# One block for routing and experts: a language-model tower on one core

## The diff under test

The two stages become one function with one block. All loops of both are written out, waits are on constants, and the helper increments are gone. The buffers of the expert part lie in `k.z`, which the routing steps have read by then, and expert weights are first loaded three steps ahead of the end of routing. The slot search starts with three pairs rather than four, gathers run four experts ahead rather than three, and the rings grow to 6 (gathered rows) and 3 (results). Index copies per expert go; indirect transfers read the index arrays directly. The low-bin products read 32 rows each, at alternating row groups, where they read 128 rows of which all but 16 were zero.

```diff
-        stage_d(nc, d, k, out)
-        stage_e(nc, d, k, out)
+        stage_de(nc, d, k, out)
...
+    PAIRS, LEAD, AHEAD = E // 2, 3, 4
+    W_RING, X_RING, Y_RING = 4, 6, 3
...
-            for s in stages:
-                sp.sem_inc(s, CREDIT)
-            for s in rows_stored + out_stored:
-                sp.sem_inc(s, 16)
-            sp.sem_inc(started, 1)
...
+                if s == STEPS - 3:
+                    for e in range(W_RING):
+                        load(e)
+            for e in range(W_RING, E):
+                load(e)
...
+            for q in rows_stored:
+                pool.wait_ge(q, 16 * (STEPS // ROUND))
+                pool.sem_inc(k.pool_waited, 1)
...
+            def gather(s):
+                if s >= E:
+                    return
+                pool.wait_ge(indices_ready, s // 2 + 1)
+                pool.sem_inc(k.pool_waited, 1)
+                if s >= X_RING:
+                    pool.wait_ge(scaled, s - X_RING + 1)
+                    pool.sem_inc(k.pool_waited, 1)
+                for hf in range(HALVES):
+                    nc.gpsimd.indirect_dma_start(ex[s % X_RING][:, hf, :], None, k.token_rows[:, :],
+                                                 bass.IndirectOffsetOnAxis(ap=k.gather_idx[:, s, hf:hf + 1], axis=0),
+                                                 bounds_check=T - 1).then_inc(gathered[s % X_RING], 16)
+
+            def add(s):
+                pool.wait_ge(scaled, s + 1)
+                pool.sem_inc(k.pool_waited, 1)
+                if s > 0:
+                    adds_landed(pool, s - 1)
+                    pool.sem_inc(k.pool_waited, 1)
+                for hf in range(HALVES):
+                    nc.gpsimd.indirect_dma_start(out[:, :], bass.IndirectOffsetOnAxis(ap=k.scatter_idx[:, s, hf:hf + 1], axis=0),
+                                                 ey[s % Y_RING][:, hf, :], None, bounds_check=T + CAP - 1, compute_op=ALU.add
+                                                 ).then_inc(added[s % 2], 16)
+
+            for s in range(AHEAD):
+                gather(s)
...
+            for s in range(E):
+                add(s)
+                gather(s + AHEAD)
...
-            def low_bins(i, c):
-
-                s = ROUND * i + c
-                pe.wait_ge(h_ready, done(s - 1))
-                for t in range(QT):
-                    mm = nc.tensor.matmul(low_ps[:, t // 2, t % 2 * D:(t % 2 + 1) * D], k.idft_low[:, QT * (c % 2) + t, :],
-                                          k.att[:, bass.ds((2 * i + c // 2) * D, D)], start=True, stop=True)
+            def low_bins(s):
+
+                need(pe, h_ready, s - 1)
+                for j in range(2):
+                    for g in range(2):
+                        bins = slice((s % 2 * 2 + g) * 32, (s % 2 * 2 + g + 1) * 32)
+                        mm = nc.tensor.matmul(low_ps[:, g, j * D:(j + 1) * D], k.idft_low[bins, QT * (s % 2) + 2 * g + j, :],
+                                              k.att[bins, s // 2 * D:(s // 2 + 1) * D], start=True, stop=True)
...
+            for q in range(LEAD):
+                columns(q)
+                pick(q)
+            e_turn(0)
+            expand(0)
+            for s in range(E):
+                e_turn(s + 1)
+                contract(s)
+                expand(s + 1)
+                q = s // 2 + LEAD
+                if q < PAIRS:
+                    (columns if s % 2 == 0 else pick)(q)
...
-            def weight_columns(i, c):
-                s, slot, par = ROUND * i + c, c % ROUND, c % 2
-                dve.wait_ge(*seen(gathered, i, c))
-                dve.wait_ge(scaled, done(s - 2))
-                nc.vector.tensor_copy(si[slot][:, :], k.scatter_idx[:, bass.ds(s, 1), :].rearrange("p a h -> p (a h)"))
-                nc.vector.tensor_tensor(wcol[par][:, :], x[slot][:, :, bass.ds(s + D, 1)].rearrange("p h a -> p (h a)"),
-                                        x[slot][:, :, D + E], ALU.mult).then_inc(weights_ready, 1)
-
-            def gather_indices(i, c):
-
-                s, slot = ROUND * i + c, c % ROUND
-                dve.wait_ge(indices_ready, done((ROUND // 2) * i + c // 2))
-                nc.vector.tensor_copy(gi[slot][:, :], k.gather_idx[:, bass.ds(s, 1), :].rearrange("p a h -> p (a h)")
-                                      ).then_inc(gi_ready, 1)
+            def weigh(s):
+                dve.wait_ge(gathered[s % X_RING], 32 * (s // X_RING + 1))
+                need(dve, scaled, s - 2)
+                nc.vector.tensor_tensor(wcol[s % 2], ex[s % X_RING][:, :, D + s], ex[s % X_RING][:, :, D + E], ALU.mult
+                                        ).then_inc(weights_ready, 1)
```

More of the change, by code:

```diff
@@ L958, in _, with stage_de @@
             ch.restart()
-def stage_d(nc, d, k, out):
+def stage_de(nc, d, k, out):
     QT = 4
@@ L968, in stage_d @@
     ROUND = 4
-    ROUNDS = STEPS // ROUND
-    with Stage(nc, "d") as st:
-        consts_set, started = st.sems("consts_set started")
+    PAIRS, LEAD, AHEAD = E // 2, 3, 4
+    W_RING, X_RING, Y_RING = 4, 6, 3
+    with Stage(nc, "de") as st:
+        consts_set = st.sems("consts_set")[0]
         rows_stored = st.sems("rows_stored0 rows_stored1 rows_stored2 rows_stored3")
@@ L1013, in stage_d @@
         gate_ps, up_ps = st.bank("gate"), st.bank("up")
-        block = st.block()
+        w_loaded = st.sems(" ".join(f"w_loaded{i}" for i in range(W_RING)))
+        gathered = st.sems(" ".join(f"gathered{i}" for i in range(X_RING)))
+        added = st.sems("added0 added1")
+        stages = st.sems("indices_ready columns_mm columns_copied bounds_ready tile_found picked compared e_turned e_xT_ready "
+                         "e_gate_mm e_up_mm e_gate_ready e_hidden_ready e_down_mm weights_ready scaled")
@@ new lines, in stage_de, with zpart @@
+        (indices_ready, columns_mm, columns_copied, bounds_ready, tile_found, picked, compared, e_turned, e_xT_ready,
+         e_gate_mm, e_up_mm, e_gate_ready, e_hidden_ready, e_down_mm, weights_ready, scaled) = stages
+        used = [0]
+        def zpart(n):
+            used[0] += n
+            return k.z[:, used[0] - n:used[0]]
+        ew = [zpart(3 * D) for _ in range(W_RING)]
+        ex = [zpart(HALVES * XW).rearrange("p (h n) -> p h n", h=HALVES) for _ in range(X_RING)]
+        ey = [zpart(HALVES * D).rearrange("p (h n) -> p h n", h=HALVES) for _ in range(Y_RING)]
@@ new lines, in stage_de @@
+        exT = [zpart(DH * CAP).rearrange("p (c n) -> p c n", c=DH) for _ in range(2)]
+        egate, ehidden = ([zpart(CAP) for _ in range(2)] for _ in range(2))
+        below = zpart(2 * HALVES * P).rearrange("p (e h n) -> p e h n", e=2, h=HALVES)
+        cts, hot = zpart(P // 2).bitcast(F16), zpart(CAP // 2).bitcast(F16)
+        bounds = zpart(2)
+        wcol = [zpart(HALVES) for _ in range(2)]
+        fine, token, empty = (zpart(2 * HALVES) for _ in range(3))
+        assert used[0] <= 12 * QT * D
@@ L1016, in _, with need, adds_landed @@
+        ex_ps = [x_ps[:, i, :] for i in range(2)]
+        pick_ps, col_ps, down_ps = low_ps, route_ps, count_ps
+        block = st.block()
+        def need(eng, sem, step):
+            if step >= 0:
+                eng.wait_ge(sem, step + 1)
+        def adds_landed(eng, s):
+            if s >= 0:
+                eng.wait_ge(added[s % 2], 32 * (s // 2 + 1))
         @block.sync
         def _(sp):
-            for s in stages:
-                sp.sem_inc(s, CREDIT)
-            for s in rows_stored + out_stored:
-                sp.sem_inc(s, 16)
@@ L1022, in _ @@
-            sp.sem_inc(started, 1)
[L1023 to L1036, removed]
+            def load(e):
+                need(sp, e_down_mm, e - W_RING)
+                sp.dma_start(ew[e % W_RING], d["experts"][e, :, :]).then_inc(w_loaded[e % W_RING], 16)
+            for s in range(STEPS):
+                rows = slice(s * QT * P, (s + 1) * QT * P)
+                sp.wait_ge(rows_ready, s + 1)
+                sp.wait_ge(x_ready, s + 1)
+                sp.dma_start(k.token_rows[rows, :].rearrange("(t p) n -> p t n", p=P), x[s % ROUND][:, :, :]
+                             ).then_inc(rows_stored[s % ROUND], 16)
+                sp.wait_ge(out_ready, s + 1)
+                sp.dma_start(out[rows, :].rearrange("(t p) n -> p t n", p=P), res[s % 2][:, :, :]
+                             ).then_inc(out_stored[s % 2], 16)
+                if s == STEPS - 3:
+                    for e in range(W_RING):
+                        load(e)
@@ L1070, in _ @@
             norm_factors(1)
-            ch.restart()
-            with pool.Fori(0, ROUNDS - 1) as i:
-                for c in range(ROUND):
-                    s = ROUND * i + c
+            for s in range(STEPS):
+                if s + 2 < STEPS:
                     norm_factors(s + 2)
[L1076 to L1082, removed]
@@ L1152, in count, with columns @@
                 mm.then_inc(counts_mm, 1)
-            def body(i, c, left=STEPS):
```

(192 more changed lines are left out.)

377 lines of the change are left out of this document (77 added, 300 removed).

## The computation

```python
x = layernorm(h)                                   # 8192 tokens x 256
scores = sigmoid(x @ gate_weight.T)                # 64 experts, 8 groups
topk_idx, topk_w = route(scores)                   # 4 best groups, then 8 experts
topk_w = topk_w / (topk_w.sum(-1) + 1e-20) * 2.5
xe = rows of x by expert, at most CAP = 256 each
ye = (silu(xe @ w1.T) * (xe @ w3.T)) @ w2.T        # per expert, 256 -> 128 -> 256
out = segment_sum(ye * weight, token)              # scatter-add to tokens
shared = (silu(x @ shared_gate.T) * (x @ shared_up.T)) @ shared_down.T
return h + out + shared
```

## Where the time went without the edit

| | us |
|---|---|
| median of 3 runs | 1177.69 (1177.34 to 1180.5) |
| the profiled execution | 1182.86 |
| its span | 1180.9 |
| TensorE busy | 930.0 (79%) |
| VectorE busy | 698.7 (59%) |
| GpSimd busy | 525.1 (44%) |
| routing stage in the span | 471.5 to 718 |
| expert stage in the span | 722.8 to the end |

### One profiled run, no edit

One profiled execution on the slowest core, in us unless ns is written; L12 is line 12 of the kernel. 1 busy time (PEld: TensorE's weight loads), 2 busy tenths in 40 slices (PEclk: granted clock), 3 DMA queues, 4 the chain that ended last, 5 costly groups with the idle time before them and its releaser, 6 DMA issues. The chain is left out here.

```text
span 1180.9 us, 18843 instructions
## 1 busy us (share of the span) xinstructions
PE 930.0 (79%) x5376; PEld 739.4 (63%) x5376; DVE 698.7 (59%) x2304; ACT 506.6 (43%) x1245; POOL 525.1 (44%) x469
## 2 busy tenths in 40 slices
PE   5997599999889997699999992866666666676651
PEld 4887456666478885588888871645445454564541
DVE  6776488999557775488888876433433334333310
ACT  4112456666445653367767661322222222232220
POOL 2120845555000000122222213677778778777783
PEclk9899599999999999799999996888988879778886
DMA  6111453333010000012222225677777777877763
GB/s 208 37 44 62 110 185 99 88 101 90 1 31 0 0 1 1 10 68 95 81 81 80 81 81 163 128 153 141 157 138 141 155 140 147 147 147 152 144 133 38
DMA packets 66225, 113.96 MB, mean 96 GB/s; under 512 B 8256, under 2 KB 45760, under 8 KB 66176
## 3 DMA queue, kind: packets, MB, share of 16 engines
q0 software_dynamic: 29776, 55.07, 26.0%
q1 hardware_dynamic: 36400, 58.30, 15.0%
HBM read 73.10 MB, written 40.24 MB: 96 GB/s over the span
## 5 line engine op out<-in xcount | busy, mean ns | idle before, releaser
L1506 POOL DMA_INDIRECT out_rows<-e_y,e_si x128 | 204.4, 1597 | 63.7 <-issue 46.4
L1492 POOL DMA_INDIRECT e_x<-token_rows,e_gi x128 | 137.8, 1077 | 50.3 <-issue 50.0
L1557 PE MATMUL e_ps_x<-const,e_x 128*128 128x128 f32 x256 | 49.7, 325 | 137.9 <-DMA e_x<-token_rows,e_gi 137.9
L678 DVE SCALAR_TENSOR_TENSOR b_conv<-b_high,bw_dw,b_conv 128x232 f32<-128x232 f32 x384 | 144.9, 454 | 13.8 <-ACT b_conv L601 13.8
L489 POOL DMA_INDIRECT b_rows<-code_table,idx x64 | 100.2, 1566 | 76.8 <-PE b_ps_back L554 60.4
L1557 PEld LDWEIGHTS e_ps_x<-const,e_x 128*128 128x128 f32 x256 | 32.5, 160 | 160.8 <-DMA e_x<-token_rows,e_gi 127.7
L1616 ACT ACTIVATE e_xT<-e_ps_x 128x512 f32<-128x512 f32 x64 | 38.2, 597 | 192.0 <-PE e_ps_x L1557 192.0
L1714 DVE TENSOR_TENSOR e_hidden<-e_ps_up,e_gate 128x256 f32<-128x256 f32 x64 | 27.2, 424 | 129.6 <-PE e_ps_up L1568 77.4
L1632 ACT ACTIVATE e_y<-e_ps_down,e_wcol 128x256 f32<-128x256 f32 x128 | 53.6, 470 | 101.8 <-DMA out_rows<-e_y,e_si 71.9
L1577 PE MATMUL e_ps_down<-e_w,e_hidden 128*128 128x256 f32 x256 | 94.8, 506 | 3.1 <-DVE e_hidden L1714 2.4
L1568 PE MATMUL e_ps_gate<-e_xT,e_w 128*128 128x256 f32 x256 | 83.8, 460 | 0.7 <-ACT e_xT L1616 0.7
(11 more groups left out here) (194 smaller groups left out, 2331.3 us busy)
## 6 DMA issues: line engine op xcount, KB each, us to landing
e_w<-in_experts SPq DMA_DIRECT2D x64, 384.0 KB, 4.0
token_rows<-d_x SPq DMA_DIRECT2D x16, 648.0 KB, 3.6
out_rows<-d_res SPq DMA_DIRECT2D x16, 512.0 KB, 4.2
code_table<-z SPq DMA_DIRECT2D x16, 256.0 KB, 2.0
z<-in_codes_T SPq DMA_DIRECT2D x4, 512.0 KB, 7.5
e_x<-token_rows,e_gi POOLq DMA_INDIRECT x128, 4.2
out_rows<-e_y,e_si POOLq DMA_INDIRECT x128
z<-in_tok_W SPq DMA_DIRECT2D x4, 256.0 KB, 5.3
```

Source lines behind the costliest of these rows:

```text
L678: ins = nc.vector.scalar_tensor_tensor(out=acc, in0=high[par][:, c, r, :, :, tap:tap + HIGH].rearrange("p u q l -> p (u q) l"), scalar=dw[ ...
L1492: nc.gpsimd.indirect_dma_start(x[slot][:, hf, :], None, k.token_rows[:, :], bass.IndirectOffsetOnAxis(ap=gi[slot][:, hf:hf + 1], axis=0), ...
L1506: nc.gpsimd.indirect_dma_start(out[:, :], bass.IndirectOffsetOnAxis(ap=si[c % ROUND][:, hf:hf + 1], axis=0), y[par][:, hf, :], None, bound ...
L1557: mm = nc.tensor.transpose(x_ps[par][:, h * CAP + hf * P:h * CAP + (hf + 1) * P], x[slot][:, hf, h * P:(h + 1) * P], k.ident)
```

## Expected

Limits taken: TensorE in the routing steps; GpSimd and the chain of adds landing one after the other in the experts. Experts 7 + changeover 8 + routing steps 4 + start 3 = 22 us; 1177.7 - 22 = 1156 us, range 1146 to 1167.

## Timing with the edit

Change in run time: -1.3%.

The changed kernel takes 1162.76 us (median of 4 runs) where the kernel before takes 1178.09 us: 15.3 us less, a ratio of 0.9865 with a 95% interval of 0.9842 to 0.9889. Timed again on another chip it took 1165.92 us against 1179.13 us, 13.2 us less, 0.9884 (0.9856 to 0.9912).

The account below looks back on a forecast made before the run.

Parts of the forecast that it names:

- Experts: Expert part: constant waits bring an expert from 6.74 to about 6.63 us, near a floor set by the adds; 7 us.
- The feared loss of 0.5 us per expert: Expert part: written-out code or changed order delays GpSimd's issue, 32 us against 15 gained, about 1195 us; chance of slower 0.04.
- Changeover: Between routing and experts: no second block, 6 us, and three pairs instead of four ahead of the first expert, 2; together 8.
- leaving out the second block: Changeover: the first column product can follow the last counts at once, without the new block's semaphore increments, 6 us earlier.
- the fourth pair: Changeover: three pairs instead of four ahead of the first expert add 2 us, since gathered rows then arrive last.
- the steps: Routing steps: 32-row products overlap pairwise, at most 0.57 us per step comes free; 0.3 taken in 13 steps, 4 us.
- the start: Start of routing: TensorE's 2.60 us wait for SyncE and 3.57 us of first products, all exposed; 3 us taken.

## Looking back

### Why the prediction came out in range, and which step failed

It forecast 1156 us, 22 us less; measured were 15.3 and, again, 13.2 us less. The time lies in the range and the direction is right, but one of four terms had no ground, and two were only partly seen.

**Experts, forecast 7 us, measured none.** This is the step that failed: "Constant waits should bring an expert to about 6.63". Before and after, 6.75 and 6.74 us passed per expert in the first pair of profiled executions, and 6.81 in a second one of the changed kernel. The limits were named rightly, GpSimd and the chain of adds that must land, but nothing in the rows said that constant waits would shorten either. GpSimd's four transfers and four gaps alone take 6.56 us. With each add waiting for the add two before instead of the one before (the results of odd experts going to a second array, so that their share is missing from the output), the changed kernel's experts took 6.575 us each and the kernel was 22 to 24 us faster, 9.1 us of it at the last adds. What stood above that floor was not loop code but the landing of the previous add. With the same edit the kernel before, loops and register waits in place, took 6.59 us. Registers or constants, the gap before a transfer is 0.30 us; written-out code was worth 0.015 us per expert. The feared loss of 0.5 us per expert from written-out code and changed order did not come either.

The Trainium skill, page "DMA: Bandwidth & Descriptors", section "Anatomy of one DMA — SWDGE (gpsimd) path", says that the fixed cost of such a transfer is mostly the wait until the target memory confirms the last byte. The trace agrees that a wait for the landing stays when nothing stands between the adds: the last ones start 3.08 and 3.10 us after the second transfer of the add before has left GpSimd. What that wait consists of no run shows.

**Changeover, forecast 8 us, measured 9.6 us, the largest single gain.** From the last store of routing to the first add it is 18.0 us instead of 27.6. Two causes are shown. Holding TensorE's first column product, which begins the slot search, until the last stores have landed, as the end of the block did, costs 6.0 us (24.0 instead of 18.0). Searching a fourth pair ahead of the first expert costs 3.0 us (21.0 instead of 18.0), since its products then end after the first gathered rows have landed. The forecast took 6 us for leaving out the second block and had that size, but it put the wait down to the new block's semaphore increments. In the kernel before SyncE first waited for the landings (waits of SyncE's queue, 716 to 724 us: us in total, times, longest):

```profile
SPq L1034 <- DMA token_rows<-d_x: 2.5, 1, 2.5
SPq L1036 <- DMA out_rows<-d_res: 1.1, 1, 1.1
```

These waits follow the last store, issued at 717.90 for 0.37 us, and so end near 722; the first column product started at 722.83. The landing is most of the wait, and the change of block with its increments less than 1 us of it. For the fourth pair the forecast took 2 us where 3.0 were measured. It did not see the new limit: the first gather waits for the last token rows, stored at 705.55 and landed at 709.29.

**Routing, forecast 4 us for the steps and 3 for the start.** The mechanism of the steps was right: ScalarE's copy covers more than half of the products' 0.76 us, and a step became 13.40 us instead of 13.75, 0.35 where 0.3 was forecast. From the first to the sixteenth store of a shared result it took 198.7 us instead of 202.8, and with the 128-row products put back into the written-out code 202.9. So the low-bin products give all of these 4 us, and the written-out loop none.

The start was read wrongly. The 3.57 us of the first products was TensorE at the lower of its two clock levels, 1.2 GHz, for most of them (granted clock 0.55 from 473.1 to 476.7 us). In another execution of the same code they took 2.00 us, and put back into the changed kernel 1.96 us, both at a granted clock of 1.00. At that level the short ones, at 1.13 us, save 0.8 us and not 2.4. The removed increments show beside it: the first products start 0.32 us after the last attention row, where 2.08 us passed in both executions of the kernel before. That is 1.8 us of the 2.60 that the forecast counted; 0.85 us of idle time stays. From the last attention row to the first store it took 37.9 us instead of 44.0 in one execution and 41.3 in another, so 6.1 or 3.4 us where 3 was forecast; how much of it is the clock can't be told from these. With the 128-row products put back, but without the increments, it took 40.0.

The Trainium skill, page "TensorE: Matmul & The Clock Gate", section "Why this matters for your kernels", says that small-K products in different row groups run at the same time, and that one of 32 rows takes as long as one of 128. The trace agrees for two groups: four products took 1.13 us instead of 1.89, while one record's duration stayed at 0.374 us against 0.380.

So the main cause of the outcome is the changeover, 9.6 us (of them 6.0 for the wait on the last stores and 3.0 for the fourth pair), and behind it the low-bin products at 6.3 us of routing (4.6 or 6.8 us by the times of the kernel with the 128-row products put back). Together they give 15.9 us, beside 15.3 and 13.2 measured. The earlier start gives up to 1.8 us more, and the experts took up to 3.4 us of it back; these are stages of single executions, and how they add up to the medians is not shown. That the forecast's three other terms sum to 15 us, as measured, is partly luck: the changeover was taken 1.6 us too small, and the term of the start rested on a duration at the lower clock.

**What stays open.** Late landings are more frequent in the executions of the changed kernel: of 59 intervals between adds, 5 and 7 lay over 7.1 us (8, 7 and 5 in three variants with the same expert code), against 3 in the one of the kernel before. Taking the wait for the previous landing away gave the kernel before 1.09% and the changed kernel 1.84 to 2.03%. That points to a landing chain that costs more after the change, but only one profiled execution of the kernel before has that chain unedited, and no run shows why landings would come later. The changed kernel also issues an expert's add ahead of the next gather instead of behind it and gathers four experts ahead instead of three; neither was tried alone.

### What to carry to other kernels

Where two stages are joined, the gain is what the seam made wait: write down which wait is the last to end there (here the landing of the final stores, then work done ahead that nobody needs yet), and look for the next limit, here the store of the rows that are gathered. Before unrolling a loop, look at the gap before its limiting instructions in the loop and in a straight stretch: here it was 0.30 us in both, and constants and straight code bought 0.015 us per expert. A chain of dependent transfers is loosened by breaking the dependence, and one experiment with a second target prices it; what it would cost to add the two targets together was not measured.

### What the runs showed of the hardware

- An indirect add of 128 rows of 1 KB mostly kept GpSimd for 1.55 to 1.62 us (1.88 at most), an indirect gather of 128 rows of 1,296 bytes for 1.01 to 1.10 us (1.35 at most). Where nothing else held it, 0.30 us passed before each, whether the waits named constants or registers.
- Landings scatter: with the dependent chain, single intervals between adds rose to 8.88 us at a median of 6.64; without it none passed 7.1 us.
- The same first products at the start of routing took 3.57 us in one execution, at a granted clock of 0.55, and 2.00 us in another of unchanged code, at 1.00, so a duration read once at the start of a stage may be the clock's.
